# Node products between the rank matmuls of the second order, ranks in three buffers, and 32 instead of 144 scatters in front

### What is the reference?

```python
# layer 0
h = (x @ W).reshape(n, HEADS, OUT_DIM)
a_src = jnp.einsum('nhc,hc->nh', h, att_src)
a_dst = jnp.einsum('nhc,hc->nh', h, att_dst)
e = jax.nn.leaky_relu(a_src[src] + a_dst[dst], NEG_SLOPE)
m = jax.ops.segment_max(e, dst, num_segments=n)
e = jnp.exp(e - m[dst])
denom = jax.ops.segment_sum(e, dst, num_segments=n)
alpha = e / (denom[dst] + 1e-16)
out = jax.ops.segment_sum(h[src] * alpha[:, :, None], dst, num_segments=n)
...
# layer 1, _typed_pass, called with (src, dst) and with (dst, src)
proj = jnp.einsum('ni,rio->rno', feat, W)
m = proj[etypes, src_idx] + bias
m = m * norm_per_edge[:, None]
return segment_sum(m, dst_idx, num_segments=n)
```

### What does the change do?

The loop of node products is written out. Its copy of X into a buffer of its own (xs) goes, the transposes read X, and the products have two PSUM banks instead of one. On TensorE they no longer stand between the two orders: in the second order each step issues its two rank matmuls, then the transposes of the next tile, then the products of this one. The ranks of both orders are kept in three buffers in turn instead of two, with one more copy and one more minimum. 32 scatters instead of 144 come ahead of the gathers of s_table, and 360 instead of 248 behind those of h_table.

```diff
--- before.py
+++ after.py
+PRODUCT_BANKS = (1, 7)
...
-BEFORE = 144
+BEFORE = 32
...
-        xs = place(2 * D, 8 * D).rearrange("p (u f) -> p u f", u=2)
-        xt = place(4 * NL).rearrange("p (u k) -> p u k", u=2)
+        xt = place(4 * NL, 8 * D).rearrange("p (u k) -> p u k", u=2)
...
-        spots_of = [cut(C0) for _ in range(2)]
+        spots_of = [cut(C0) for _ in range(3)]
...
@@ -384,29 +383,18 @@
         @block.scalar
         def _(act):
 
-            x_copied, x_turned, xt_ready, multiplied, _ = lin
-
-            def copy_x(t, u):
-                act.wait_ge(x_turned, t)
-                act.sem_inc(gate, 1)
-                act.activation(xs[:, u % 2, :], X[:, ds(t, 1), :].rearrange("p a f -> p (a f)"), ACT.Copy).then_inc(x_copied, 1)
-
-            def product(t, u, last=False):
-                if not last:
-                    copy_x(t + 1, u + 1)
-                act.wait_ge(x_turned, t + 2)
-                act.activation(xt[:, u, :], PS[:, TURN_BANKS[u], 0:2 * NL], ACT.Copy).then_inc(xt_ready, 1)
+            def keep_product(t):
                 act.wait_ge(multiplied, t + 1)
-                act.sem_inc(gate, 1)
-                act.activation(Hn[:, ds(t, 1), :].rearrange("p a f -> p (a f)"), PS[:, 1, 0:XW], ACT.Copy).then_inc(product_out, 1)
-
-            act.wait_ge(x_in, 48)
-            act.wait_ge(spread, 1)
-            act.activation(xs[:, 0, :], X[:, 0, :], ACT.Copy).then_inc(x_copied, 1)
-            with act.Fori(0, NT // 2) as i:
-                for u in range(2):
-                    product(2 * i + u, u)
-            product(NT - 1, 0, last=True)
+                act.activation(Hn[:, t, :], PS[:, PRODUCT_BANKS[t % 2], 0:XW], ACT.Copy).then_inc(product_out, 1)
+
+            for t in range(NT):
+                act.wait_ge(x_turned, t + 1)
+                if t > 1:
+                    act.wait_ge(multiplied, t - 1)
+                act.activation(xt[:, t % 2, :], PS[:, TURN_BANKS[t % 2], 0:2 * NL], ACT.Copy).then_inc(xt_ready, 1)
+                if t:
+                    keep_product(t - 1)
+            keep_product(NT - 1)
 
             with act.Fori(0, C0 // 8) as i:
                 for u in (0, 1, 2, 4, 5, 6):
@@ -505,30 +493,20 @@
             def mm(*args, **kw):
                 return pe.matmul(*args, **kw)
 
-            def products():
-
-                x_copied, x_turned, xt_ready, multiplied, _ = lin
-
-                def turn_x(t, u):
-                    pe.wait_ge(x_copied, t + 1)
-                    for c in range(2):
-                        last = pe.transpose(PS[:, TURN_BANKS[u % 2], c * NL:(c + 1) * NL], xs[:, u % 2, c * P:(c + 1) * P], identf[:, :])
-                    last.then_inc(x_turned, 1)
-
-                def tile(t, u, last=False):
-                    if not last:
-                        turn_x(t + 1, u + 1)
-                    pe.wait_ge(xt_ready, t + 1)
-                    for c in range(2):
-                        last_ = mm(PS[:, 1, 0:XW], xt[:, u, c * NL:(c + 1) * NL], Wg[:, c, :], start=c == 0, stop=c == 1)
-                    last_.then_inc(multiplied, 1)
-
-                pe.sem_inc(x_turned, 1)
-                turn_x(0, 0)
-                with pe.Fori(0, NT // 2) as i:
-                    for u in range(2):
-                        tile(2 * i + u, u)
-                tile(NT - 1, 0, last=True)
+            def turn_x(t):
+                if t > 1:
+                    pe.wait_ge(xt_ready, t - 1)
+                for c in range(2):
+                    last = pe.transpose(PS[:, TURN_BANKS[t % 2], c * NL:(c + 1) * NL], X[:, t, c * P:(c + 1) * P], identf[:, :])
+                last.then_inc(x_turned, 1)
+
+            def product(t):
+                pe.wait_ge(xt_ready, t + 1)
+                if t > 1:
+                    pe.wait_ge(product_out, t - 1)
+                for c in range(2):
+                    last = mm(PS[:, PRODUCT_BANKS[t % 2], 0:XW], xt[:, t % 2, c * NL:(c + 1) * NL], Wg[:, c, :], start=c == 0, stop=c == 1)
+                last.then_inc(multiplied, 1)
 
             pe.wait_ge(made, 2)
             pe.wait_ge(rows_in, 128)
@@ -549,12 +527,20 @@
                 pe.wait_ge(tiles_in, d + 1)
                 mm(PS[:, 3, 0:T1], ones16[0:NT, :], ohj[0:NT, 0, 0:T1], start=True, stop=True).then_inc(tiles_out, 1)
                 pe.wait_ge(base_split, d + 1)
+                if d:
+                    pe.wait_ge(wg_ready, 1)
+                    pe.wait_ge(x_in, 48)
+                    turn_x(0)
                 for k in range(NT):
                     n = d * NT + k
                     if n >= 3:
                         pe.wait_ge(picked, n - 2)
                     mm(PS[:, RANK_BANKS[n % 3], 0:C0], trib[:, :], mask[:, k, :], start=True, stop=False)
                     mm(PS[:, RANK_BANKS[n % 3], 0:C0], add_base[0:BOTH, k, :], ab[0:BOTH, :], start=False, stop=True).then_inc(ranked, 1)
+                    if d:
+                        if k + 1 < NT:
+                            turn_x(k + 1)
+                        product(k)
 
             def permute():
 
@@ -579,8 +565,6 @@
                 last.then_inc(perm_out, 1)
 
             positions(0)
-            pe.wait_ge(wg_ready, 1)
-            products()
             positions(1)
             pe.wait_ge(product_out, NT)
             pe.wait_ge(placed, 1)
@@ -829,16 +813,18 @@
                 dve.sem_inc(base_split, 1)
                 v(cp(spots_of[0], beyond))
                 v(cp(spots_of[1], beyond))
+                v(cp(spots_of[2], beyond))
                 dve.wait_ge(tiles_out, d + 1)
                 v(ts(q0[:, 0:T1], PS[:, 3, 0:T1], float(NT - 1), ALU.min))
                 v(cp(tile_of[d], q0[64 * d:64 * d + 1, 0:T1]))
                 for k in range(NT):
                     dve.wait_ge(ranked, d * NT + k + 1)
-                    if k > 1:
-                        dve.wait_ge(picked, d * NT + k - 1)
-                    dve.copy_predicated(spots_of[k % 2], mask[:, k, :].bitcast(u16), PS[:, RANK_BANKS[(d * NT + k) % 3], 0:C0]).then_inc(picked, 1)
+                    if k > 2:
+                        dve.wait_ge(picked, d * NT + k - 2)
+                    dve.copy_predicated(spots_of[k % 3], mask[:, k, :].bitcast(u16), PS[:, RANK_BANKS[(d * NT + k) % 3], 0:C0]).then_inc(picked, 1)
                 dve.wait_ge(picked, d * NT + NT)
                 v(tt(pos[:, 0:C0], spots_of[0], spots_of[1], ALU.min))
+                v(tt(pos[:, 0:C0], pos[:, 0:C0], spots_of[2], ALU.min))
                 v(cp(t0[:, 0:C0].bitcast(i32), pos[:, 0:C0]))
                 v(ts(t1[:, 0:C0].bitcast(i32), t0[:, 0:C0].bitcast(i32), 7, ALU.logical_shift_right))
                 v(ts(t2[:, 0:C0].bitcast(i32), t0[:, 0:C0].bitcast(i32), P - 1, ALU.bitwise_and))
```

More of the change, by code:

```diff
@@ L204, in build_program @@
         wg_ready = sem("wg_ready")
-        lin = [sem(name) for name in ("x_copied", "x_turned", "xt_ready", "multiplied", "product_out")]
-        product_out = lin[4]
+        x_turned, xt_ready, multiplied, product_out = sem("x_turned"), sem("xt_ready"), sem("multiplied"), sem("product_out")
         masked, totals, counted, based = sem("masked"), sem("totals"), sem("counted"), sem("based")
```

### What did one profiled run look like?

The page is one execution under the profiler, slowest core; times in us unless marked ns, Lnnn a source line. Parts: engine busy times, 40 slices in busy tenths (PEclk is TensorE's granted clock), DMA queues, the critical chain, the costliest instruction groups (busy, mean ns, idle before and its releaser), DMA issues.

```text
span 3062.2 us, 50372 instructions
## 1 busy us (share of the span) xinstructions
PE 2548.3 (83%) x11184; PEld 1406.8 (46%) x11185; DVE 1932.4 (63%) x5568; ACT 774.2 (25%) x2148; POOL 2050.7 (67%) x2080
## 2 busy tenths in 40 slices
PE   6789839999997978878678999999999968777771
PEld 2423215555555655555433444555555533333330
DVE  6089929999999877777773000355555555555557
ACT  0249814444443111111123333222222200000000
POOL 2048867777776777777777770577777767777771
PEclk7579969999998899899889999999999966777775
DMA  1010010000002333333443443567666643333333
GB/s 56 6 41 0 11 47 5 5 5 5 5 5 36 105 105 105 104 105 104 75 141 127 150 150 149 180 206 204 203 203 204 203 100 105 105 105 105 104 104 62
DMA packets 165839, 293.84 MB, mean 96 GB/s; under 512 B 55826, under 2 KB 74628, under 8 KB 165764
## 3 DMA queue, kind: packets, MB, share of 16 engines
q0 software_dynamic: 85760, 168.17, 23.6%
q1 hardware_dynamic: 80004, 124.76, 11.2%
HBM read 180.77 MB, written 112.00 MB: 96 GB/s over the span
## 4 chain that ended last, share of the span: by engine, by line
PE 37%; issue 19%; POOL 18%; DVE 12%; DMA 8%; DVEq 4%; ACT 1%; ACTq 0%; POOLq 0%
PE PS L506 36%; POOL WR L345 11%; POOL order_table L349 6%; DMA WR<-y_table,rows_of 4%; DMA WR<-h_table,idx 4%; DVE arena L921 2%; DVEq L242 2%; DVE M L929 2%; DVE X L750 1%; DVE WR L1016 1%; DVEq L929 1%; DVE n L1050 1%; PE PS L515 1%; DVE arena L747 0%; DVE ACC L987 0%
## 5 line engine op out<-in xcount | busy, mean ns | idle before, releaser
L506 PE MATMUL PS<-WR,arena 128*128 128x512 f32 (+2 forms) x3216 | 1193.4, 501 | 128.0 <-DVE WR L1016 93.1
L345 POOL DMA_INDIRECT WR<-y_table,rows_of x832 | 792.0, 952 | 372.2 <-issue 209.4
L506 PEld LDWEIGHTS PS<-WR,arena 128*128 128x128 f32 (+1 forms) x3216 | 516.6, 176 | 640.5 <-issue 295.8
L506 PE MATMUL PS<-WR 128*128 128x257 f32 (+2 forms) x1724 | 629.1, 476 | 142.1 <-DMA WR<-y_table,rows_of 90.3
L349 POOL DMA_INDIRECT order_table<-load,spot x392 | 437.8, 1117 | 301.4 <-DVEq L852 170.4
L1107 DVE TENSOR_TENSOR ACC<-ACC,PS 128x257 f32 x816 | 346.0, 424 | 447.2 <-PE PS L506 431.6
L506 PEld LDWEIGHTS PS<-WR 128*128 128x128 f32 (+2 forms) x1724 | 341.1, 219 | 471.7 <-DMA WR<-y_table,rows_of 323.0
L921 DVE TENSOR_REDUCE arena<-PS 128x8 f32<-128x1024 f32 x416 | 506.1, 1221 | 58.3 <-PE PS L506 58.3
L506 PE MATMUL PS<-arena 128*128 128x128 bf16 (+2 forms) x4260 | 473.9, 258 | 35.1 <-DVE arena L921 27.6
L345 POOL DMA_INDIRECT WR<-h_table,idx x416 | 410.8, 988 | 136.4 <-issue 104.6
L345 POOL DMA_INDIRECT arena<-s_table,idx x416 | 393.5, 946 | 137.3 <-issue 98.7
(11 more groups left out here) (167 smaller groups left out, 1716.6 us busy)
## 6 DMA issues: line engine op xcount, KB each, us to landing
y_table<-ACC SPq DMA_DIRECT2D x200, 256.0 KB, 2.0
y_table<-WR SPq DMA_DIRECT2D x200, 256.0 KB, 2.8
WR<-y_table,rows_of POOLq DMA_INDIRECT x832, 3.1
arena<-s_table,idx POOLq DMA_INDIRECT x416, 2.3
WR<-h_table,idx POOLq DMA_INDIRECT x416, 2.8
order_table<-load,spot POOLq DMA_INDIRECT x392
WR<-L_gnn_Wf SPq DMA_DIRECT2D x2, 2048.0 KB, 11.1
WR<-L_gnn_Wb SPq DMA_DIRECT2D x2, 2048.0 KB, 12.0
```

The costliest lines, as they stand in the source:

```text
L345: pool.indirect_dma_start(out=to, out_offset=None, in_=table, in_offset=bass.IndirectOffsetOnAxis(ap=column, axis=0)).then_inc(done, 16)
L506: return pe.matmul(*args, **kw)
```

### What were the times without the change?

| | us |
|---|---|
| median of 3 runs (3057.09 to 3058.60) | 3057.89 |
| the profiled execution, time / span | 3064.16 / 3062.2 |
| PE busy over the span | 2548.3 (83%) |
| DVE busy | 1932.4 (63%) |
| POOL busy | 2050.7 (67%) |
| ranks of the first order, tail on DVE starts | 62.97 |
| second order's masks and loads on DVE, start to end | 66.4 to 74.4 |
| node products, first copy to the next matmul | 60.6 to 149.9 |
| second order: totals on PE | 149.9 to 155.9 |
| second order: scan and base, then rank matmuls | 156.0 to 161.3, to 183.4 |
| first scatter issued | 188.2 |
| permutation's first one-hots on DVE | 190.9 |

### What happened to the run time?

The kernel now needs 1.8% less time.

| | before | after |
|---|---|---|
| median of 4 runs each, us | 3058.24 (3057.09 to 3060.15) | 3002.91 (3002.05 to 3006.57) |
| span of the profiled execution, us | 3062.2 | 3000.1 |

The ratio is 0.9821, 95% interval 0.9804 to 0.9838: 55.3 us faster by the medians, 62.1 us by the two spans.

A forecast was written before the change was run, and what follows sets the result against it. Path: TensorE's until the permutation, VectorE's through the attention, then TensorE and GpSimd nearly in step from y_table's first gather. Products 57 + front 51 - rear 47 = 61 us gained (23 with cold clock); predicted 3001 us, range 2988 to 3040.

The forecast's parts named there:

- The end of the second order's ranks: Products step, TensorE: ranks end near 126 us, 57 earlier, if the clock climbs (6 in 10); near 164, 19 earlier, at 1.2 GHz.
- The reason given for the climb: TensorE's products among rank matmuls: the interleaved stream has fewer gaps than ranks alone; climb to 2.4 GHz given 6 in 10.
- Front scatters: Before the maxima: 32 scatters end inside the permutation, first gather of s_table about 0.2 us after it, 51 us gained.
- its way to a slower kernel: Whole kernel: cold clock leaves 19, weight load eats half of 51, rear scatters cost 50; about 3064 us; slower 0.04.
- Rear scatters: Ahead of y_table: 112 more scatters take 142 us, 97 fit GpSimd's idle time, 45 do not; with cold restart 47 us lost.
- the prediction's sum: Whole kernel: 57 + 51 - 47 = 61 us gained, or 23 with a cold clock.

### Why was the prediction right?

The main cause of the 55 us is that the node products no longer wait for a copy of X on ScalarE at every tile, and that TensorE then runs them at 2.4 GHz instead of 1.2. Before, each tile ran through a chain: product, its copy out of PSUM, the copy of X, the transposes, the next product. TensorE idled about 1 us of every 3.6 at 1.2 GHz. Now the transposes read X directly, there are two PSUM banks for products, and ScalarE copies the next transposed tile ahead of the last product. TensorE's stream closes up, and the granted clock goes to 2.4 GHz. Of the 2.4 us by which a tile became shorter (3.55 to 1.14, with the products by themselves), 1.0 was waiting, and 1.4 is the same work, 2.5 us of it, done in 1.14. The first scatter, which marks the end of the sort, comes at 130.2 us instead of 188.2. With all of that and the scatters split as before (144 in front), the kernel took 3002.85 us: the whole gain.

A ladder of variants shows the parts. The last row is the change as made; the two above it have the new products in one piece ahead of the second order's rank matmuls.

| products | us a tile | clock | first scatter | kernel, us |
|---|---|---|---|---|
| before: loop, copy of X | 3.55 | 0.50 | 188.2 | 3058.24 |
| written out only | 3.38 | 0.50 | 184.7 | 3056.18 (one run) |
| no copy of X, two banks; ScalarE copies the last product out first | 1.94 | 1.00 | 149.9 | 3023.46 (one run) |
| ScalarE copies the next transposed tile first | 1.14 | 1.00 | 130.4 | 3004.43 |
| and the products between the rank matmuls (the change) | 1.73 with the ranks | 1.00 | 130.2 | 3002.91 |

The first two rows have 144 scatters in front, the others 32; as the split is worth nothing (below), their times can be set side by side. About 33 us come with the copy of X gone, where the clock rises, and 19 with the order on ScalarE. The second bank was not run alone; in the third row it can't help, since there a product waits until the last one is out of its bank.

Point by point:

- The end of the second order's ranks was forecast 57 us earlier if the clock climbs, and 19 if it stays at 1.2 GHz; it came 58.0 earlier (183.4 to 125.4 us). The clock climbed, to which the prediction gave 6 in 10. The Trainium skill ("TensorE: Matmul & The Clock Gate", Part 1: The HAM clock gate) says that the clock is held at half by default and that activity releases it. The trace of the products agrees: 0.50 through the old ones with their gaps, 1.00 from 85 to 120 us in the closed stream.
- The reason given for the climb missed. The prediction put it down to the mix: the interleaved stream has fewer gaps than ranks alone. It did not price the products by themselves. Issued in one piece between the two orders, as before, they reach 1.00 as well and the kernel takes 3004.43 us. The clock rose as forecast, but the forecast's reason for it was not needed, so the step came out right partly by luck. Their place between the rank matmuls is worth 1.5 us at most, which is within the spread of the runs. In one piece, the ranks behind them cost their old 22 us at 0.50 and the second scan starts at 97.4 us; between the rank matmuls, the scan starts at 75.3 us, but from there to the first scatter it is 54.9 us instead of 33.0, so the two ways end together.
- Front scatters: 51 us forecast, 46.4 measured (the maxima's lead grows from 58.0 to 104.4). The first gather came 0.9 us after the end of VectorE's last write, where 0.2 was forecast, and TensorE's idle time ended on its landing only at 327.8 us, 6.0 us after its issue against 2.5 before (429.93 to 432.43). The 4 MB weight load had begun 1.1 us ahead of the gather: the DMA share is 1.11 from 327 to 334 us. In the kernel before the load began at 378.7 us, 51 us ahead of the first gather. The prediction named this meeting only in its way to a slower kernel, where it ate half of the 51; its sum put it at nothing. From first gather to first maximum the five kernels with 32 or 100 scatters in front take 9.5 to 9.8 us, the three with 144, where the gather comes long after the load's start, 5.8 to 5.9. No run moved the load alone.
- The attention, which the change doesn't touch, took 4.4 us less in the profiled execution (1086.0 to 1081.6 us from first maximum to last sum). That is no gain of the change: with the old products and only the split changed it took 1080.6, and with the old loop only written out 1081.3. The profiled execution of the kernel before was a long one.
- Rear scatters: 47 us lost forecast, 48.4 measured, as TensorE's wait for y_table grew from 5.1 to 53.5 us. With 144 scatters in front and the new products it is 5.8 us again and the time the same. The two ends cancel, and with the old products the split alone took 3061.16 us against 3057.42.
- The three steps as measured make 58.0 + 46.4 - 48.4 = 56.0 us, against 55.3 by the medians and 61 in the prediction's sum. Most of the difference is the front. That sum gives 2997 us; the prediction said 3001 without a reason for the 4 us between them, so that 3001 lies closer to 3002.9 than the sum does is luck.
- What the prediction could have drawn from its own numbers: 46 in front and 48 behind are both avoidable. With 100 scatters in front the kernel took 2954.72 us, 48 below the change as made.
- The third buffer for the ranks was not tried alone. In the first order, where nothing else changed, a rank copy comes every 0.88 us, each after 0.29 us of waiting for TensorE, in the kernel before and in the changed one, so no gain of it shows there. Its extra copy and minimum put the end of the second order's masks and loads at 75.3 us instead of 74.4.

### What carries over to other kernels?

Where an engine of the main path sits at the low clock, look for the short waits in every step of its loop and for who ends them. One copy taken off the feeding engine's chain let the clock rise and made the gap smaller, and a changed order of the copies closed it, while putting other matmuls beside the stream added almost nothing. Work that an in-order queue must do some time should be split by the free time on either side of what others wait for; count in the trace how much fits each, and check both ends, since a gain in front can be given back behind to the microsecond. When two parts of a change cancel, the total hides it; run each part alone. And before a difference between two profiles is explained, look how far each profiled execution lies from its kernel's median.

### What did the runs show of the hardware?

- Scatters that GpSimd issues beside the permutation are slow but harmless there. A scatter takes 0.96 us with 0.30 between two when it runs behind the permutation, and 1.53 us beside it, one every 1.83 us:

```profile
354.56 1.53 POOL L349 DMA_INDIRECT order_table<-load,spot  x1 [0.31 <-issue]
356.39 1.53 POOL L349 DMA_INDIRECT order_table<-load,spot  x1 [0.30 <-issue]
```

  1.83 us is also about the time of eight of VectorE's operations in the permutation (155 of them in 35.0 us, VectorE busy throughout). VectorE hardly pays: from its first one-hot to the memset the permutation took 188.4 us in the changed kernel with 144 scatters in front and 187.8 with 32. The Trainium skill ("SBUF — State Buffer", Who interferes with whom) says that GpSimd and some VectorE instructions share a pair of ports under an exclusive lock, so that the loser blocks; the lengthened scatters fit that, but that the ports are the cause is not shown here.
- A stream of rank matmuls that the profile shows as fully busy stays at 0.50 for 22 us, while the products with gaps of 0.54 us in 1.94, once at 1.00, stay there. The shown busy share of PE does not by itself tell which clock a stretch will get.
